# Splitting the leaky step of a graph attention layer into a linear part per node and a max per edge

**Trace summary.** One profiled execution on the slowest core, in us unless ns is written; L12 is line 12 of the kernel. 1 busy time (PEld: TensorE's weight loads), 2 busy tenths in 40 slices (PEclk: granted clock), 3 DMA queues, 4 the chain that ended last, 5 costly groups with the idle time before them and its releaser, 6 DMA issues. The chain is left out here.

```text
span 2907.4 us, 39829 instructions
## 1 busy us (share of the span) xinstructions
PE 2657.2 (91%) x11263; PEld 1806.1 (62%) x11263; DVE 2508.2 (86%) x5389; ACT 1480.1 (51%) x3558; POOL 1234.8 (42%) x1126
## 2 busy tenths in 40 slices
PE   6999999798998499999997998984999999999996
PEld 4777777443343278888883443332888888866665
DVE  6989998699999767677766999997999999689997
ACT  3545555245554433333331555554888888635554
POOL 0012220478887233333326788862333333124443
PEclk8999999899999799999998999996999999999998
DMA  8989999668888578877765788977999999779998
GB/s 321 341 307 321 319 319 341 234 202 247 253 244 251 169 259 277 272 267 262 266 227 184 217 251 245 252 203 232 376 357 356 343 347 346 242 209 252 250 252 150
DMA packets 318996, 782.29 MB, mean 269 GB/s; under 512 B 53584, under 2 KB 54128, under 8 KB 308570
## 3 DMA queue, kind: packets, MB, share of 16 engines
q1 hardware_dynamic: 220152, 539.68, 52.9%
q0 software_dynamic: 96176, 236.29, 32.6%
q10 hardware_dynamic: 2452, 3.79, 0.4%
HBM read 468.08 MB, written 328.75 MB: 274 GB/s over the span
## 5 line engine op out<-in xcount | busy, mean ns | idle before, releaser
L984 PE MATMUL bank<-wr,nT_e 128*128 128x512 f32 x1264 | 600.4, 619 | 65.0 <-DVE z_e L818 54.2
L1159 PE MATMUL bank<-whi,t_hi 128*128 128x512 f32 x1256 | 521.3, 415 | 24.3 <-DVE t_lo L421 24.3
L1161 PE MATMUL bank<-whi,t_lo 128*128 128x512 f32 x1256 | 498.5, 397 | 0.0
L1160 PE MATMUL bank<-wlo,t_hi 128*128 128x512 f32 x1256 | 497.7, 396 | 0.0
L984 PEld LDWEIGHTS bank<-wr,nT_e 128*128 128x128 f32 x1264 | 236.9, 198 | 324.8 <-issue 287.0
L1023 POOL DMA_INDIRECT turned<-touched,node_slot x157 | 175.9, 1120 | 311.0 <-DMA turned<-in_x 287.1
L1023 POOL DMA_INDIRECT vin<-touched,node_slot x157 | 170.6, 1087 | 320.9 <-DMA vin<-rows 297.9
L1159 PEld LDWEIGHTS bank<-whi,t_hi 128*128 128x128 f32 x1256 | 237.5, 189 | 74.1 <-issue 17.5
L713 POOL DMA_INDIRECT ring_e<-rows,dst_row x158 | 209.1, 1324 | 168.6 <-POOLq L87 133.6
L1161 PEld LDWEIGHTS bank<-whi,t_lo 128*128 128x128 f32 x1256 | 236.9, 189 | 56.5
L1160 PEld LDWEIGHTS bank<-wlo,t_hi 128*128 128x128 f32 x1256 | 238.0, 190 | 45.6
(11 more groups left out here) (257 smaller groups left out, 5909.7 us busy)
## 6 DMA issues: line engine op xcount, KB each, us to landing
rows<-t_row SPq DMA_DIRECT2D x312, 512.0 KB, 3.8
touched<-acc_e SPq DMA_DIRECT2D x158, 256.0 KB, 4.3
xin<-in_x SPq DMA_DIRECT2D x156, 256.0 KB, 4.6
xTin<-in_xT SPq DMA_DIRECT2D x156, 256.0 KB, 3.5
vin<-rows SPq DMA_DIRECT2D x156, 256.0 KB, 3.9
turned<-rows SPq DMA_DIRECT2D x156, 256.0 KB, 5.1
turned<-in_x SPq DMA_DIRECT2D x156, 256.0 KB, 5.9
out<-g_shifted SPq DMA_DIRECT2D x156, 256.0 KB, 4.6
```

The source lines that it names most:

```text
L984: pe.matmul(psR[b][:, :], nT[:, b, cc, :], wr[:, cc, :], start=(cc == 0), stop=False)
L1159: pe.matmul(ps, hi[:, cc, :], whi[:, cc, :], start=(cc == 0), stop=False)
L1160: pe.matmul(ps, hi[:, cc, :], wlo[:, cc, :], start=False, stop=False)
L1161: last = pe.matmul(ps, lo[:, cc, :], whi[:, cc, :], start=False, stop=(cc == KC - 1))
```

**Timings so far.**

- time, median of 3 (lowest to highest): 2910.72 us (2909.84 to 2910.98)
- profiled execution: time, span: 2909.22 us, 2907.4 us
- mean granted TensorE clock: 0.957 of full speed
- TensorE matmul busy: 2657.2 us (91%)
- VectorE busy: 2508.2 us (86%)
- ScalarE busy: 1480.1 us (51%)
- GpSimd busy: 1234.8 us (42%)
- DMA: 782.29 MB, mean 269 GB/s

**Reference program.**

```python
xl = (x @ Wl + bl).reshape(N, H, C)
xr = (x @ Wr + br).reshape(N, H, C)
e = jax.nn.leaky_relu(xl[src] + xr[dst], 0.2)
logits = jnp.einsum('ehc,hc->eh', e, att)
m = jax.ops.segment_max(logits, dst, num_segments=N)
p = jnp.exp(logits - m[dst])
s = jax.ops.segment_sum(p, dst, num_segments=N)
alpha = p / s[dst]
out = jax.ops.segment_sum(xl[src] * alpha[..., None], dst, num_segments=N)
...
h = jax.nn.elu(h)          # between the layers
```

**Change tried.** For s = xl + xr, leaky(s) = 0.2 s + 0.8 max(s, 0). In the second layer, the transform stores in each row four more values, the sums by head of 0.2 att * xl (the first half gets four zeros in their place, so halves stay equal in length), and the edge pass computes max(s, 0) * (0.8 att) in one VectorE instruction, adds it up by head and adds the stored four values of each node to the logits, once per group of tiles. The part 0.2 att * xr is the same for all edges of a destination and drops out of the softmax. The separate products of VectorE and GpSimd are gone in that layer. In the transform, GpSimd multiplies by 0.2 att, VectorE sums by head, and the clipping to negative values goes from VectorE to ScalarE (as Relu of -x). The ring of stored sums has 5 places instead of 6 in the second layer. The first layer is as it was.

```diff
@@ -38,7 +38,8 @@
 TR = 4
 DR = 5
 MR = 8
-AR = 6
+AR = (6, 5)
+SPLIT = (False, True)
 WR = 6
 ZR = 3
 GT = 4
@@ -114,7 +115,7 @@
     def sb(name, shape, dt=F32):
         return ctx.enter_context(nc.sbuf_tensor(name, shape, dt))
 
-    rows = [nc.dram_tensor(f"rows{l}", [N, 2, D], F32, kind="Internal") for l in range(2)]
+    rows = [nc.dram_tensor(f"rows{l}", [N, 2, D + H * l], F32, kind="Internal") for l in range(2)]
     touched = [nc.dram_tensor(f"touched{l}", [P * T, D], F32, kind="Internal") for l in range(2)]
     ordered = nc.dram_tensor("ordered", [P * T + T, 2], I32, kind="Internal")
     trails = [nc.dram_tensor(f"trails{l}", [P, 2 * H], F32, kind="Internal") for l in range(2)]
@@ -578,14 +579,20 @@
     return group(nc, c, f"e{layer}", "w_loaded w_high w_low b_loaded chain ready transposed featT root z leaky product product_own logit "
               "bottom exps shares weighted weighted_too near_added summed trail_set trail_stored others_loaded "
               "share_exps share_sums share_in share_T share_copied shared joined cleared",
-              stored=AR)
+              stored=AR[layer])
+
+
+def globals_of(layer):
+
+    return AR[layer], SPLIT[layer]
 
 
 def edge_pass(nc, layer, g, s, block):
 
 
 
-    T, w = g["T"], g["w"]
+    T, w, AR, split = g["T"], g["w"], globals_of(layer)[0], globals_of(layer)[1]
+    DX = D + H * split
     table, touched, trails = g["rows"][layer], g["touched"][layer], g["trails"][layer]
     att, wr, bias_ones = g["att"][layer], g["wr"], g["bias_ones"]
     same, gap, start_gap, first_end = (g[k] for k in ("same", "gap", "start_gap", "first_end"))
@@ -657,7 +664,7 @@
         def sb(name, shape, dt=F32):
             return c.enter_context(nc.sbuf_tensor(f"{name}_e{layer}", shape, dt))
 
-        ring = sb("ring", [P, R, 3, D])
+        ring = sb("ring", [P, R, 3, DX])
         nT = sb("nT", [P, 2, KC, P])
         z = sb("z", [P, ZR, 2, D])
         w1, w2 = sb("w1", [P, WR, D]), sb("w2", [P, WR, D])
@@ -723,6 +730,8 @@
                 pool.dma_start(w1[:, b:b + 2, :], w2[:, b:b + 2, :], accum_op=ALU.add).then_inc(w_added[b // 2], 16)
 
             def product_own(t):
+                if split:
+                    return
                 b = t % ZR
                 pool.wait_ge(s["leaky"], t + 1)
                 pool.tensor_tensor(z[:, b, 0, :], z[:, b, 0, :], att[:, :], ALU.mult).then_inc(s["product_own"], 1)
@@ -815,23 +824,32 @@
                 dve.wait_ge(got[u], got0[u] + 32 * (t // R + 1))
                 dve.wait_ge(s["root"], t + 1)
                 need(dve, s["logit"], t - ZR + 1)
-                dve.tensor_tensor(z[:, b, :, :], psR[t % 2][:, :].unsqueeze(1).to_broadcast([P, 2, D]), ring[:, u, 1:3, :],
+                dve.tensor_tensor(z[:, b, :, :], psR[t % 2][:, :].unsqueeze(1).to_broadcast([P, 2, D]), ring[:, u, 1:3, 0:D],
                                   ALU.add).then_inc(s["z"], 1)
 
             def leaky(t):
                 b = t % ZR
                 dve.wait_ge(s["z"], t + 1)
+                if split:
+                    dve.scalar_tensor_tensor(z[:, b, :, :], z[:, b, :, :], 0.0, att[:, :].unsqueeze(1).to_broadcast([P, 2, D]),
+                                             ALU.max, ALU.mult).then_inc(s["leaky"], 1)
+                    return
                 dve.scalar_tensor_tensor(z[:, b, :, :], z[:, b, :, :], SLOPE, z[:, b, :, :], ALU.mult, ALU.max).then_inc(s["leaky"], 1)
 
             def product(t):
+                if split:
+                    return
                 b = t % ZR
                 dve.wait_ge(s["leaky"], t + 1)
                 dve.tensor_tensor(z[:, b, 1, :], z[:, b, 1, :], att[:, :], ALU.mult).then_inc(s["product"], 1)
 
             def logits(t):
                 b, i = t % ZR, group_of[t]
-                dve.wait_ge(s["product"], t + 1)
-                dve.wait_ge(s["product_own"], t + 1)
+                if split:
+                    dve.wait_ge(s["leaky"], t + 1)
+                else:
+                    dve.wait_ge(s["product"], t + 1)
+                    dve.wait_ge(s["product_own"], t + 1)
                 dve.tensor_reduce(columns2(lg, i)[:, :, :, t - first[i] + 1], z[:, b, :, :].rearrange("p a (h c) -> p a h c", h=H), AX.X,
                                   ALU.add).then_inc(s["logit"], 1)
 
@@ -843,6 +861,10 @@
                 a, b = span(i)
                 l, m = columns2(lg, i), peak[:, 0:b - a]
                 dve.wait_ge(s["logit"], t + 1)
+                if split:
+                    u = at % R
+                    link(dve.tensor_tensor(l[:, :, :, 1:], l[:, :, :, 1:],
+                                           ring[:, u:u + n, 1:3, D:DX].rearrange("p n a h -> p a h n"), ALU.add))
                 if i:
                     dve.tensor_scalar(l[:, SRC, :, 0], columns(top, i - 1)[:, :, sizes[i - 1]], gap[:, at:at + 1], None, ALU.add)
                 link(dve.tensor_tensor(l[:, OWN, :, 1:], l[:, OWN, :, 1:], start_gap[:, at:at + n].unsqueeze(1).to_broadcast([P, H, n]),
@@ -875,8 +897,8 @@
                 shares = columns2(lg, i)[:, :, :, t - first[i] + 1].unsqueeze(3).to_broadcast([P, 2, H, C])
                 dve.wait_ge(s["shares"], i + 1)
                 need_weights_free(dve, t)
-                dve.tensor_tensor(heads(w1[:, b, :]), heads(ring[:, u, 2, :]), shares[:, SRC, :, :], ALU.mult)
-                dve.tensor_tensor(heads(w2[:, b, :]), heads(ring[:, u, 1, :]), shares[:, OWN, :, :], ALU.mult).then_inc(s["weighted_too"], 1)
+                dve.tensor_tensor(heads(w1[:, b, :]), heads(ring[:, u, 2, 0:D]), shares[:, SRC, :, :], ALU.mult)
+                dve.tensor_tensor(heads(w2[:, b, :]), heads(ring[:, u, 1, 0:D]), shares[:, OWN, :, :], ALU.mult).then_inc(s["weighted_too"], 1)
 
             def accumulate(t):
                 b = t % WR
@@ -1027,7 +1049,7 @@
 
 def second_signals(nc, c):
 
-    return group(nc, c, "t1", "vectors_loaded shifted wr_loaded negative exps features transposed high low multiplied left",
+    return group(nc, c, "t1", "vectors_loaded shifted wr_loaded negative exps features transposed high low multiplied left attended left_att",
               loaded=VR, stored=VR)
 
 
@@ -1050,7 +1072,9 @@
         vin = sb("vin", [P, VR, D])
         mn = sb("mn", [P, 4, D])
         hi, lo = sb("t1_hi", [P, 3, KC, P], F32R), sb("t1_lo", [P, 2, KC, P], F32R)
-        row = sb("t1_row", [P, VR, 2, D])
+        row = sb("t1_row", [P, VR, 2, D + H])
+        att_low = sb("t1_att_low", [P, D])
+        by_att = sb("t1_by_att", [P, 2, D])
         replaced, replaced0 = g["gathered"], list(g["gathered_before"])
         for t in range(n_tiles):
             g["gathered_before"][t % VR] += 16
@@ -1064,7 +1088,7 @@
 
             def store(t):
                 r, u = size(t), t % VR
-                sp.wait_ge(s["left"], t + 1)
+                sp.wait_ge(s["left_att"], t + 1)
                 sp.dma_start(table[t * P:t * P + r, :, :], row[0:r, u, :, :]).then_inc(s["stored"][u], 16)
 
             pipeline(n_tiles, [(load, 11), (store, 0)])
@@ -1078,7 +1102,13 @@
                 pool.wait_ge(s["loaded"][u], 16 * (t // VR + 1))
                 fetch_over(pool, g, 0, vin[0:r, u, :], t, r, replaced[u])
 
-            pipeline(n_tiles, [(fetch, 0)])
+            def attend(t):
+                r, b = size(t), t % 2
+                pool.wait_ge(s["left"], t + 1)
+                need(pool, s["left_att"], t - 1)
+                pool.tensor_tensor(by_att[0:r, b, :], row[0:r, t % VR, 1, 0:D], att_low[0:r, :], ALU.mult).then_inc(s["attended"], 1)
+
+            pipeline(n_tiles, [(fetch, 8), (attend, 0)])
 
         @block.scalar
         def _(act):
@@ -1086,10 +1116,16 @@
             act.dma_start(add_bias[:, :], bcast(w["bias1"])).then_inc(s["vectors_loaded"], 16)
             act.dma_start(g["wr"][:, :, :], weight_view(w["Wr1"])).then_inc(s["wr_loaded"], 16)
 
+            def negative(t):
+                r, u, b = size(t), t % VR, t % 4
+                act.wait_ge(replaced[u], replaced0[u] + 16 * (t // VR + 1))
+                need(act, s["features"], t - 3)
+                act.activation(mn[0:r, b, :], vin[0:r, u, :], ACT.Relu, scale=-1.0).then_inc(s["negative"], 1)
+
             def exps(t):
                 r, b = size(t), t % 4
                 act.wait_ge(s["negative"], t + 1)
-                act.activation(mn[0:r, b, :], mn[0:r, b, :], ACT.Exp).then_inc(s["exps"], 1)
+                act.activation(mn[0:r, b, :], mn[0:r, b, :], ACT.Exp, scale=-1.0).then_inc(s["exps"], 1)
 
             def high(t):
                 r, b = size(t), t % 3
@@ -1097,7 +1133,7 @@
                 need(act, s["multiplied"], t - 2)
                 act.copy(hi[:, b, :, 0:r], chunks(psT[b][:, :])[:, :, 0:r]).then_inc(s["high"], 1)
 
-            pipeline(n_tiles, [(high, 4), (exps, 7)])
+            pipeline(n_tiles, [(high, 4), (exps, 7), (negative, 8)])
             act.wait_ge(s["wr_loaded"], 16)
 
         @block.vector
@@ -1106,18 +1142,17 @@
```

(27 more changed lines are left out.)

**Predicted.** The prediction took VectorE to bound the second edge pass, with the gathers next and TensorE limiting the transform. A 47 us gain less 6 us of costs (4 jitter, 2 later stage) gave -41 us: 2870 us, range 2842 to 2900.

**Effect.** The edit saved 1.7% of the run time.

| | before | after |
|---|---|---|
| time, median | 2910.28 us (2909.0 to 2910.98) | 2860.16 us (2858.78 to 2861.03) |
| span of the profiled execution | 2907.4 us | 2857.1 us |
| ratio | | 0.9828, 95% interval 0.9816 to 0.9839 |

A forecast was written before the change was run, and what follows sets the result against it.

The forecast's parts named there:

- VectorE bounds the edge pass: Second edge pass: in its steady 300 us VectorE is busy 297.3 and TensorE 275.8, so VectorE sets the pace.
- 5.5 us a tile before: Second edge pass of the old kernel: time per tile, from 77 products in 420 us.
- The forecast took 0.9 off at once: Second edge pass: dropping VectorE's 907 ns product brings VectorE alone from 5.5 to 4.6 us a tile, 69 us in all.
- The gathers take over at about 4.9 us a tile: Second edge pass: 4.7 us a tile of DMA work does not shrink and node rows grow by 32 bytes; gain 47 us.
- TensorE stays the limit in the transform; 4 us for jitter: Second layer's transform: TensorE takes 3.23 us a tile, VectorE keeps some 0.8 us of slack; 4 us charged.
- 2 us for the longer rows: Later stage that reads the stretched rows: 2 us charged.
- The way to a slower end: Transform: GpSimd's new 1284 ns product holds up VectorE's two-SBUF-input step; 157 tiles lose 110 us, 2975 us; slower 0.11.
- The 2.65 us that the forecast gave VectorE beside the hold: Transform: VectorE's time per tile without the wait; 2.65 + 1.28 = 3.9 us against TensorE's 3.23.
- -47: Second edge pass: gain of 0.6 us a tile over 79 tiles, with the gathers as the new limit.

**Why the prediction was right.**

The second layer's edge pass ran faster because VectorE, which had set its pace, lost a product of 0.907 us a tile (0.23 of it a hold by GpSimd's product, which went too). The pass came from 5.17 to 4.52 us a tile, measured from the first to the last addition into z, and stopped there at TensorE, with VectorE close behind. That is 51.2 us; 2.7 us were lost ahead of it and 1.8 gained behind it, which makes the 50.3 us of span. The effect and its place were forecast rightly; the size came out by luck, as the new limit was named wrongly.

- *"VectorE bounds the edge pass."* Right. With VectorE's product alone left out of the old kernel the time was 2877.7 us, with GpSimd's alone 2893.4, with both 2859.0, against 2910.4. The gains of 33 and 17 us add up to 50, nearly the 51 of both. Part of the recorded 0.907 us was GpSimd's doing: with GpSimd's product left out the VectorE product took 0.68. The forecast took 0.9 off at once, which is right only because both products went: with VectorE's alone left out the pace fell by 0.43 us, since GpSimd's product then held up other steps.
- *"5.5 us a tile before."* Wrong by 0.33: 77 products were divided into a window of 420 us that began 18 us before the first addition. First to last addition gives 5.17.
- *"The gathers take over at about 4.9 us a tile."* This step failed. TensorE took over, at 4.45 us of work and a pace of 4.52. Leaving out a fifth of the DMA traffic changed nothing (2861.1 us). With a quarter of the product with Wr left out the pace was 4.36, VectorE's limit; with half of the logit sums left out too it was 3.96, and only there did TensorE wait for gathers. The step took a busy share, 0.86, times the time of a tile as DMA work of 4.7 us that cannot shrink, and went to 4.9 without a reason. It did shrink: from 1640 to 1840 us, where the additions are 5.27 us apart before and 4.48 after, it was 0.89 x 5.27 = 4.7 us a tile before and 0.98 x 4.48 = 4.4 after, with the same transfers a little longer, and 1.03 x 3.98 = 4.1 with TensorE and VectorE relieved. The two errors, 0.33 too long before and 0.38 too long after, cancelled in the difference: 0.6 us a tile was forecast, 0.65 measured. That is luck.
- *"TensorE stays the limit in the transform; 4 us for jitter."* Right in size. Without the new GpSimd and VectorE work there the kernel took 2856.2 us, 4 less. The traces show it as drain rather than jitter: product and sums of the last tile now stand before its store, which comes 3.4 us after its xl is ready instead of 0.7. The transform's pace did not change (3.2 us a tile).
- *"2 us for the longer rows."* Nothing of it showed: the edge pass takes 4.51 us a tile without them (both products left out of the old kernel) and 4.52 with them, and what follows its last addition takes 944.1 us with them and 945.9 in the old kernel.
- *The way to a slower end, GpSimd's product holding up the VectorE step with two SBUF inputs.* The mechanism is there, and the price was not. In the profiled run the step took 856 ns for 684, and 0.6 us of VectorE's slack was left. In six other runs with the same transform it took 1400 to 1481 ns, VectorE was busy 388 to 395 of 400 us, and the transform's pace was still 3.20 to 3.23 us a tile. So one product takes up to all of VectorE's slack and costs no time. With the product made twice the step took 2409 ns and the kernel 3017.1 us; there GpSimd's own work of 3.9 us a tile was over TensorE's 3.2 as well, so that loss is not shown to be the hold's alone. The 2.65 us that the forecast gave VectorE beside the hold was a sum of recorded lengths, which overlap: with five steps of 3.42 us by their lengths the transform still ran at 3.21 us a tile.

The sum was -47 + 4 + 2 = -41 us, and the traces show -51.2 + 2.7 - 1.8 = -50.3. It came so near only because the two large errors, the pace before and the pace after, had the same sign on the two sides of a subtraction; the range was wide enough for the rest, not the reasoning sharp enough.

**What to carry to other kernels.**

Before naming the next limit, compute every engine's work for a tile from start-to-start distances (the period of a group of matmuls, first to last start over the count), not from busy shares or windows that hold a stage's start: here TensorE's 4.45 us stood in the trace of before as the distance of its quickest repeats (1602.96, 1607.41, 1611.86 us and so on), and two paces got by such divisions, 5.5 and 3.5 us, were 0.3 us too long. Work on GpSimd that nobody waits for is not free: put back for nothing, a product of 1.06 us a tile cost 19 us, through VectorE instructions that it held up. When two engines are within 0.1 us of each other, relieving one gains little: 0.86 us a tile less for TensorE gained 0.16, 12 us in all, and then VectorE was the limit.

**What the runs showed of the hardware that was not expected.**

- The hold by GpSimd moves: with the VectorE product that it used to hold up gone, it lengthened another step from 742 to 943 ns, and a step on 4 columns from 231 to 972. And it varies: the same step of the same transform had a mean of 856 ns in one run and 1400 to 1481 in six others.
- Recorded lengths of VectorE instructions in a row can exceed their distance: 0.68 us long, 0.60 to 0.61 apart where the next does not wait for the result.
- The DMA engines' busy time for nearly the same transfers is no constant. From 1640 to 1840 us it was 4.7 us a tile with the additions 5.27 us apart (old kernel), 4.4 at 4.48 (changed) and 4.1 at 3.98 (TensorE and VectorE relieved).
- Four matmuls of 4 columns, with 128x128 weights each, cost 0.36 us a tile where TensorE is the limit, 0.09 each.
